# Weight products by blocks, attention tiles spread among them, and the next tile's projection spread over the router groups, on eight cores

## The chip, the cores and the metric

The kernel runs on the 8 NeuronCores of one Trainium2 chip, each with its own sequence of the batch (4096 tokens of 1024 features) and its own copy of all weights; the cores exchange nothing. The time is device microseconds of the slowest core.

## The reference, cut to what matters

```python
x = x + attn(layernorm(x))        # norm over the 1024 features
x = x + ffn(layernorm(x))

def attn(x):                      # channel attention: 8 heads of 16 channels
    qkv = rmsnorm(x) * norm_weight @ w_qkv.T
    q, k = l2norm over tokens(q, k)
    out = softmax(q @ k.T per head, 16 x 16) @ v
    return out @ w_out.T

def ffn(x):
    Q, K = x @ W_Q.T, x @ W_K.T
    out = branch(Q, K, V_fwd, W_fwd, U_fwd) \
        + alpha_bi * branch(Q @ W_inv.T, K @ W_inv.T, W_inv_exp, V_inv, U_inv)
    return out @ W_O.T

def branch(Q, K, V, W, U):        # 8 experts of rank 64
    prod = (Q @ V) * cumsum over tokens(K @ W)
    weights = softmax(gelu(Q @ router_w1.T + b1) @ router_w2.T + ...)
    return (prod * weights) @ U.T / token_number
```

The attention's 16 x 16 matrices need sums over all tokens of a core, so no ffn tile can start before the last attention tile.

## The kernel before, in words

Everything lies with features on the 128 partitions and tokens along the free axis, in 8 tiles of 512 tokens. The program is written as one list of operations; a planner (`_Plan`, from line 53) gives each engine its operations in the order of the list and puts in the semaphore waits that the data need. **The order of the list is therefore the order on each engine.** PSUM has 8 banks, which `bank()` (L412) hands out in rotation, leaving out pinned ones; a matmul into a bank waits until the last reader of that bank is done. Products leave PSUM through `evac`, which takes ScalarE (ACT) and VectorE (DVE) in turn. Weight loads are cast from f32 to bf16 by DMAs on GpSimd's queue (POOL, at most 14 on their way); plain f32 loads and the stores are on SyncE's (SP).

**Stage 1, the weights.** The ffn's matrices are multiplied out once, so that a tile needs only the four products RF, RI (router), XV, YW and the output matrix UW. A *group* is 8 matmuls of 128x128 by 128x512 into one bank and one evacuation. `xvf` (8 groups), `rf` (16) and `hmat` (16) need W_Q; `xvf` reads all of Vf and one block of W_Q per group, and Vf, W_Q (8 blocks) and R1T (2 halves) are loaded in this order. The QKV weight `wg` comes on SP's queue; between the two halves of `rf` DVE scales it, copies it, PE averages it (`bm`), and DVE centres it into `wq`.

**Stage 2, attention and the rest of the weights.** For each tile t: `a_front` squares x on ACT (one operation of 4096 columns), PE projects x to q, k, v (32 matmuls of 385 columns, into four pinned banks), DVE adds the squares (three operations), and PE sums them over the partitions (8 matmuls of one column). `a_mid` makes the scale from the sums (4 copies and 3 small operations on DVE, Ln and Exp on ACT) and evacuates q, k, v with it. `a_back` adds q and k to two Gram matrices (pinned banks G1, G2) and stores v. Between them lie 8 groups of `ri`, `xvi`, `wiy2`, `ywf` or `ywi`: two before `a_mid`, two before `a_back`, four after it; tiles 6 and 7 have none. Then come the attention's softmax, beside `uw` groups, its output matrix WAT, the first ffn tile's projection and norm, the other `uw` groups and `bw`.

**Stage 3, eight ffn tiles** (`tile`, L859). `proj(s+1)`: 8 matmuls of WAT by v, each in a bank of its own and followed by a DVE addition to x (`ybuf`), every second by a square on ACT. Then 16 router groups on yn, each with a Gelu on ACT and, after the next group, 4 matmuls of 8 columns (`logits`); `tree`, `stats` and `center` for the next tile's norm are issued at groups 3 and 10. Then the gate's softmax (DVE and ACT), 8 pairs of groups YW and XV with a scan, a copy and two or three multiplications on DVE, and 8 output groups of 9 matmuls.

Of the kernel before, what the change touches and what calls it, by code (L numbers as in the profile page):

```python
# [236 lines left out]
def _host_prep(inp):  # L237
# [8 lines left out]
    w["WQ"] = _blocks(g["L0_ffn_W_Q"], 128)  # L246
# [45 lines left out]
def build_program():  # L292
# [27 lines left out]
    XV = fix("XV", 8192, BF16)  # L320
    YW = fix("YW", 8192, BF16)
# [3 lines left out]
    vfm = fix("vfm", T, BF16)  # L325
    WAT = fix("WAT", 1024, BF16)
# [57 lines left out]
    wg = at("wg", 3072, F32, X + 40 * K)  # L384
# [13 lines left out]
    sb16 = at("sb16", 1024, BF16, uw_off + 6176 + 8192)  # L398
# [4 lines left out]
    wg16 = at("wg16", 3072, BF16, X + 32 * K)  # L403
# [92 lines left out]
    def evac(out, in_, scale=None):  # L496
        flip[0] ^= 1
        if flip[0]:
# [32 lines left out]
    cast(Vf(), "Vf", 0, 4096)  # L531
    for a in range(8):
        cast(WQ(a * 1024, (a + 1) * 1024), "WQ", a * 1024, (a + 1) * 1024)
    cast(R1T(0, 4096), "R1T", 0, 4096)
    dma("sync", wg(), dw["wqkv"])
    cast(R1T(4096, 8192), "R1T", 4096, 8192)
# [3 lines left out]
    cast(identb(), "ident", 0, 128)  # L540
    cast(wout(), "wout", 0, 1024)
    cast(R2T(), "R2T", 0, 64)
# [4 lines left out]
    dw["x"] = dx  # L547


    def group(dst, lhs, rhs, scale=None):  # L550
        b = bank()
        for k in range(8):
            mm(b(), lhs(k), rhs(k), k == 0, k == 7)
        evac(dst, b(), scale)
# [7 lines left out]
    def xvf(a):  # L562
        group(row(XV, a, 0), lambda k: blk(WQ, a, k), lambda k: row(Vf, k, 0, 512, 512))

    def rf(a, hf):
        group(row(RF, a, hf * 512), lambda k: blk(WQ, a, k),
              lambda k: R1T(hf * 4096 + k * 512, hf * 4096 + (k + 1) * 512))

    def hmat(a, hf):
        def rhs(k):  # L570
            v = WQ(hf * 4096, (hf + 1) * 4096)
            ap = v.ap.rearrange("p (a k n) -> p a k n", a=4, k=8)[:, :, k, :]
            return _V(ap, v.iv)
        group(row(Hm, a, hf * 512), lambda k: blk(WinvT, a, k), rhs)

    def ri(a, hf):
        group(row(RI, a, hf * 512), lambda k: row(Hm, k, a * 128, 128),
              lambda k: R1T(hf * 4096 + k * 512, hf * 4096 + (k + 1) * 512))
# [18 lines left out]
    def uw(a, hf):  # L597
        group(row(UW, a, hf * 512), lambda k: blk(U, a, k), wot(hf),
              alpha() if a >= 4 else None)

    def bw(hf):
        group(biasW(hf * 512, (hf + 1) * 512), lambda k: bTb(k * 128, (k + 1) * 128),
              wot(hf), asc())

    for a in range(8):
        xvf(a)
    for a in range(8):
        rf(a, 0)


    for c in range(8):
        vts(wg(c * 384, (c + 1) * 384), wg(c * 384, (c + 1) * 384), gamma(c, c + 1), ALU.mult)
    vcopy(wg16(), wg())
    bm = bank()
    for c in range(8):
        mm(_V(bm().ap[:, 0:384], bm().iv), onesD(), wg16(c * 384, (c + 1) * 384), c == 0, c == 7)
    wq3 = wq().re("p (c n) -> p c n", c=8)
    vtt(_V(wq3.ap[:, :, 0:384], wq3.iv), wg().re("p (c n) -> p c n", c=8),
        _V(bm().ap[:, 0:384].unsqueeze(1).broadcast_to([128, 8, 384]), bm().iv), ALU.subtract)
    vset(_V(wq3.ap[:, :, 384:386], wq3.iv), 1.0 / 1024.0)  # L620

    for a in range(8):
        rf(a, 1)


    G1 = bank(pin=True)
    G2 = bank(pin=True)
    qn = [0]
    held = {}

    def a_front(t):
        xb = xbs[t % 3]
        act(sq16(), xb(), AF.Square)
# [8 lines left out]
        s3 = sqt()  # L642
        vtt(s3, sq16(0, 1024), sq16(1024, 2048), ALU.add)
        vtt(s3, s3, sq16(2048, 3072), ALU.add)
        vtt(sb16(), s3, sq16(3072, 4096), ALU.add)
        for j in range(4):
            b = bs[j]
            for h in range(2):
                mm(_V(b().ap[:, 385:386], b().iv),
                   sb16(h * 512 + j * 128, h * 512 + (j + 1) * 128), onesD(0, 1),  # L650
                   False, h == 1, loose=True)
        held[t] = bs

    def a_mid(t):
        bs = held[t]
# [18 lines left out]
    def a_back(t):  # L674
        tiles = held.pop(t)
        b = bank()
# [10 lines left out]
    loadx(0)  # L687
    loadx(1)
    loadx(2)
    for a in range(8):  # L690
        hmat(a, 0)
        hmat(a, 1)
    for a in range(8):
        cast(Winv(a * 1024, (a + 1) * 1024), "Winv", a * 1024, (a + 1) * 1024)
    cast(Wiy(), "Wiy", 0, 4096)
    a_front(0)
    for a in range(8):
        ri(a, 0)
        if a == 1:
            a_mid(0)  # L700
        if a == 3:
            a_back(0)
    loadx(3)
    for a in range(8):
        cast(WK(a * 1024, (a + 1) * 1024), "WK", a * 1024, (a + 1) * 1024)
    a_front(1)
    for a in range(8):
        ri(a, 1)
        if a == 1:
            a_mid(1)  # L710
        if a == 3:
            a_back(1)
    loadx(4)
    a_front(2)
    for a in range(8):
        xvi(a)
        if a == 1:
            a_mid(2)
        if a == 3:
            a_back(2)  # L720
    cast(Wf(), "Wf", 0, 4096)
    loadx(5)
    a_front(3)
    for a in range(8):
        wiy2(a)
        if a == 1:
            a_mid(3)
        if a == 3:
            a_back(3)
    loadx(6)  # L730
    a_front(4)
    for a in range(8):
        ywf(a)
        if a == 1:
            a_mid(4)
        if a == 3:
            a_back(4)
    dma("sync", y0(), dx[:, 0:4096])
    loadx(7)
    cast(WOT(0, 4096), "WOT", 0, 4096)  # L740
    cast(WOT(4096, 8192), "WOT", 4096, 8192)
    for a in range(8):
        cast(U(a * 1024, (a + 1) * 1024), "U", a * 1024, (a + 1) * 1024)
    a_front(5)
    for a in range(8):
        ywi(a)
        if a == 1:
            a_mid(5)
        if a == 3:
            a_back(5)  # L750
    dma("sync", y1(), dx[:, 4096:8192])
    a_front(6)
    a_mid(6)
    a_back(6)
    a_front(7)
    a_mid(7)
    a_back(7)
# [3 lines left out]
    act(temp(), temp(), AF.Exp)  # L761
    g1 = G1()
# [4 lines left out]
    bk = bank()  # L767
# [6 lines left out]
    act(rkb(), bk1, AF.Sqrt)  # L774
    vts(ssq(), ssq(), 1e-12, ALU.max)
# [13 lines left out]
    for a in range(2, 4):  # L789
        uw(a, 0)  # L790
        uw(a, 1)
# [7 lines left out]
    def proj(s):  # L799
        y = ybuf[s % 3]  # L800
        for c in range(8):
            b = bank()
            mm(b(), WAT(c * 128, (c + 1) * 128), vfm(s * 512, (s + 1) * 512), True, True)
            yc = y(c * 512, (c + 1) * 512)
            vtt(yc, yc, b(), ALU.add)
            if c % 2:
                act(sqB((c - 1) * 512, (c + 1) * 512), y((c - 1) * 512, (c + 1) * 512), AF.Square)
# [36 lines left out]
    proj(0)  # L844
    tree(0)
    for a in range(4, 8):
        uw(a, 0)
        uw(a, 1)
# [4 lines left out]
    bw(0)  # L853
    bw(1)
# [4 lines left out]
    def tile(s):  # L859
# [6 lines left out]
        if not last:  # L866
            proj(s + 1)
# [11 lines left out]
        pend = None  # L879
        for g in range(16):  # L880
# [17 lines left out]
        l4 = lg().ap[:, 0:64].rearrange("p (b e) -> p b e", b=4)  # L898
        vtt(lgS().re("p (b e) -> p b e", b=4), _V(l4, lg().iv),
            _V(rb().ap.unsqueeze(1).broadcast_to([128, 4, 16]), rb().iv), ALU.add)  # L900
        unpin(lg)
        l8 = lgS().re("p (g e) -> p g e", e=8)
        vred(mxS(), l8, mx=True)
        vtt(l8, l8, _V(mxS().ap.unsqueeze(2).broadcast_to([128, 8, 8]), mxS().iv), ALU.add)
        act(lgS(), lgS(), AF.Exp)
        vred(smS(), l8)
        vrecip(smS(), smS())
        vtt(smS().re("p (b f) -> p b f", f=2), smS().re("p (b f) -> p b f", f=2),
            _V(nv(s * 4, s * 4 + 4).ap.unsqueeze(2).broadcast_to([128, 4, 2]), nv().iv), ALU.mult)
        vtt(l8, l8, _V(smS().ap.unsqueeze(2).broadcast_to([128, 8, 8]), smS().iv), ALU.mult)  # L910
        vcopy(wx().re("p (e r) -> p e r", r=8),
              _V(lgS().ap.unsqueeze(2).broadcast_to([128, 64, 8]), lgS().iv))
        if not last:
            rstd(s + 1)
# [14 lines left out]
        for k in range(8):  # L929
# [11 lines left out]
            vcopy(init, _V(cu.ap[:, 511:512], cu.iv))  # L941
            bx = bank()
# [3 lines left out]
            if k == 1:  # L946
# [71 lines left out]
```

How the kernel before makes its waits and increments, by code:

```python
    def program(self, name, eng, sems):  # L172
        for op in self.ops[name]:
            for d in op.waits:
                eng.wait_ge(sems[d.dsem or d.eng], d.val)
            inst = op.emit(eng)
            if op.dsem is not None:
                inst.then_inc(sems[op.dsem], 16)
            elif op.needed:
                inst.then_inc(sems[name], 1)
# [813 lines left out]
        @block.sync  # L994
        def _(eng):
            P.program("sync", eng, sems)
            for key, op in P.slot_last.items():
                if key[0] == "sync":
                    eng.wait_ge(sems[key], op.val)
```

## Time and profile before

| | |
|---|---|
| time, median of 3 runs | 1007.71 us (1006.7 to 1008.58) |
| profiled execution: time / span of its slowest core | 1007.49 / 1005.9 us |
| spans of the 8 cores | 1000.0 to 1005.9 us |
| busy: PE, DVE, ACT | 89%, 49%, 24% |
| chain that ended last | PE 79%, DVE 8%, ACT 6%, issue 4%, DMA 3% |

The profile shows the slowest core. The device time is 1.6 us longer than its span. A busy PE is not PE at its full pace: the same matmul of 512 columns takes twice the time where the granted clock is halved.

### The profile page before, as it was taken

To read this page: it belongs to the slowest core of one execution; us is meant where nothing else is said; L and a number is where in the kernel's file an instruction comes from. 1 tells how busy PE (TensorE), PEld (TensorE's weight loads), DVE (VectorE), ACT (ScalarE), POOL (GpSimd) and SP (SyncE) were. 2 spreads that over 40 slices of the span, in tenths; PEclk is the share of its full clock that TensorE was granted. 3 is DMA by queue.
4 is the path that set the end of the run, shared out by engine and by line. 5 is a ranking of instruction groups with operands and counts; after the bars stand their busy time and mean duration, and the time that the engine had idled before them with its cause. 6 is when DMAs were issued, how large, how long until landed. Compare 5 with 4: busy or idle time off the path is not lost.

```text
span 1005.9 us, 12232 instructions; the slowest of 8 cores (1000.0 to 1005.9 us)
## 1 busy us (share of the span) xinstructions
PE 897.2 (89%) x4604; PEld 411.6 (41%) x4604; DVE 496.5 (49%) x692; ACT 242.5 (24%) x325; POOL 32.6 (3%) x65
## 2 busy tenths in 40 slices
PE   3679888888779699999989989998998998999998
PEld 1234344444344244344434434444443443444443
DVE  0041333223327927736754772673675377275064
ACT  0011223223334440132043023104203302311310
POOL 4000300020000000000000000000000000000000
PEclk9789999999879899989989999999999999999999
DMA  9975791459600200310130040022013002002002
GB/s 144 190 126 83 100 169 26 63 86 194 160 12 11 84 1 1 114 54 1 53 115 1 1 167 1 2 83 85 1 42 126 1 1 84 1 1 84 1 1 84
DMA packets 20793, 64.19 MB, mean 64 GB/s; under 512 B 3584, under 2 KB 3840, under 8 KB 17536
## 3 DMA queue, kind: packets, MB, share of 16 engines
q0 software_dynamic: 8784, 28.10, 17.9%
q1 hardware_dynamic: 11952, 35.31, 9.4%
q8 instruction: 38, 0.62, 0.2%
q14 instruction: 19, 0.16, 0.1%
HBM read 74.72 MB, written 16.78 MB: 91 GB/s over the span
## 4 chain that ended last, share of the span: by engine, by line
PE 79%; DVE 8%; ACT 6%; issue 4%; DMA 3%; POOL 0%; DVEq 0%; ACTq 0%; POOLq 0%
PE pb L436 77%; DMA R1T<-R1T 3%; ACT sq L450 3%; DVE sqt L457 2%; PE pb L434 2%; DVE ybuf L457 1%; DVE P L457 1%; ACT hb L450 1%; DVE sb L457 1%; ACT L450 1%; DVE sqB L457 0%; POOL WQ L427 0%; DVE qkv L470 0%; DVE nvar L457 0%; DVE wg L470 0%
## 5 line engine op out<-in xcount | busy, mean ns | idle before, releaser
L436 PE MATMUL pb<-yn,RF 128*128 128x512 bf16 x512 | 129.9, 408 | 3.2 <-DVE ybuf L457 3.2
L436 PE MATMUL pb<-P,UW 128*128 128x512 bf16 x512 | 123.5, 379 | 2.2 <-DVE P L457 1.8
L450 ACT ACTIVATE hb<-pb,r1b 128x512 bf16<-128x512 f32 x128 | 87.1, 687 | 145.9 <-PE pb L436 145.8
L436 PE MATMUL pb<-yn,XV 128*128 128x512 bf16 x512 | 120.9, 379 | 0.0
L436 PE MATMUL pb<-yn,YW 128*128 128x512 bf16 x512 | 120.9, 379 | 0.0
L436 PE MATMUL pb<-yn,RI 128*128 128x512 bf16 x512 | 117.8, 378 | 0.0
L457 DVE TENSOR_TENSOR ybuf<-ybuf,pb 128x512 f32<-128x512 f32 x128 | 81.2, 684 | 46.9 <-PE pb L436 46.8
L450 ACT ACTIVATE sqB<-ybuf 128x1024 f32<-128x1024 f32 x32 | 33.8, 1057 | 254.2 <-DVE ybuf L457 250.9
L938 DVE TENSOR_TENSOR_SCAN cum<-one,carry,pb 128x512 f32<-128x512 f32 x64 | 81.8, 1278 | 23.9 <-PE pb L436 23.7
L436 PEld LDWEIGHTS pb<-P,UW 128*128 128x128 bf16 x512 | 50.0, 98 | 66.7 <-issue 8.0
L436 PEld LDWEIGHTS pb<-yn,XV 128*128 128x128 bf16 x512 | 50.1, 98 | 60.4
L436 PEld LDWEIGHTS pb<-yn,RF 128*128 128x128 bf16 x512 | 48.6, 102 | 62.4 <-issue 21.1
L436 PEld LDWEIGHTS pb<-yn,YW 128*128 128x128 bf16 x512 | 49.2, 98 | 56.6
L436 PEld LDWEIGHTS pb<-yn,RI 128*128 128x128 bf16 x512 | 45.0, 97 | 45.6
L457 DVE TENSOR_TENSOR rst<-pb,rst 128x512 f32<-128x512 f32 x8 | 5.5, 692 | 109.9 <-ACT rst L450 109.9
L434 PE MATMUL pb<-R2T,hb 128*128 128x8 bf16 x512 | 31.5, 167 | 27.8 <-ACT hb L450 27.8
L434 PEld LDWEIGHTS pb<-R2T,hb 128*128 128x128 bf16 x512 | 31.0, 98 | 59.7 <-issue 34.2
L457 DVE TENSOR_TENSOR cum<-cum,pb 128x512 f32<-128x512 f32 x64 | 44.0, 688 | 14.1 <-PE pb L436 11.9
L434 PE MATMUL pb<-wq,xb 128*128 128x385 bf16 x256 | 45.2, 335 | 0.0
L457 DVE TENSOR_TENSOR P<-cum,pb 128x512 bf16<-128x512 f32 x64 | 42.2, 680 | 0.0
L436 PE MATMUL pb<-R1T,Hm 128*128 128x512 bf16 x128 | 31.9, 410 | 6.6 <-DVE qkv L470 6.6
L450 ACT ACT_TABLE_LOAD x18 | 23.1, 1283 | 55.2 <-PE pb L436 39.7
(142 smaller groups left out, 803.7 us busy)
## 6 DMA issues: line engine op xcount, KB each, us to landing
ybuf<-xT SPq DMA_DIRECT2D x8, 2048.0 KB, 8.8
outT<-ybuf SPq DMA_DIRECT2D x64, 256.0 KB, 2.1
xb<-xT POOLq DMA_DIRECT2D x8, 1024.0 KB, 17.0
WQ<-WQ POOLq DMA_DIRECT2D x8, 256.0 KB, 17.5
R1T<-R1T POOLq DMA_DIRECT2D x2, 1024.0 KB, 36.6
WinvT<-WinvT POOLq DMA_DIRECT2D x8, 256.0 KB, 39.1
Winv<-Winv POOLq DMA_DIRECT2D x8, 256.0 KB, 11.2
WK<-WK POOLq DMA_DIRECT2D x8, 256.0 KB, 29.6
```

The lines of the kernel that those rows point to most:

```text
L434: return e.matmul(out.ap, lhsT.ap, rhs.ap, start=start, stop=stop, skip_group_check=True)
L436: return e.matmul(out.ap, lhsT.ap, rhs.ap, start=start, stop=stop)
L450: P.add("scalar", lambda e: e.activation(out.ap, in_.ap, func, **kw), rd=rd, wr=[out.iv])
L457: P.add("vector", lambda e: e.tensor_tensor(out.ap, a.ap, b.ap, op), rd=[a.iv, b.iv], wr=[out.iv])
L938: return e.tensor_tensor_scan(cu.ap, one.ap.broadcast_to([128, 512]), by().ap, init.ap, ALU.mult, ALU.add)
```

## The change

- **Loads.** W_Q is laid out by rows of its own; it and the first half of R1T come in 8 alternating blocks, then the second half of R1T and Vf in 4 blocks each, then `wg` (now on POOL's queue), the transposed W_inv, Vix, and the first three x tiles.
- **`eight`** computes RF's two halves and XV's first as eight groups at once: the loop over the blocks k is outside, that over the 8 banks inside, and all eight banks are evacuated at the end.
- The work on `wg` stands between `hmat` groups. wg, wg16 and a second `sb` buffer get other places.
- **Attention tiles** are cut into `squares(t+1)` (four squares of 1024 columns and the three additions, among the groups of tile t), `project(t)` (old `a_front` without the squares, and `a_mid`, with nothing in between) and `gram(t)` (old `a_back`, after the third group). 64 groups are dealt out: 16 before tile 0, then 8, 8, 8, 4, 4, 3, 3 per tile, 2 + 1 + 1 after tile 7's projection, and 6 beside the attention's softmax.
- All `uw` and `bw` groups are now after it, evacuated by ACT alone.
- **ffn tiles**: `proj(s+1, c)` stands after router group c, `tree` after group 8, `stats` and `center` after group 13; `logits` are two groups behind, the last two after the first YW and the first XV group; the gate's softmax follows them, and its transposition comes after the third YW group.

```diff
-    for a in range(8):
-        xvf(a)
-    for a in range(8):
-        rf(a, 0)
...
+    def eight(dsts, lhs, rhs):
+        bs = [bank() for _ in range(8)]
+        for k in range(8):
+            for a in range(8):
+                mm(bs[a](), lhs(a, k), rhs(k), k == 0, k == 7)
+        for a in range(8):
+            evac(dsts(a), bs[a]())
...
+    for k in range(8):
+        cast(WQ(k * 1024, (k + 1) * 1024), "WQ", k * 1024, (k + 1) * 1024)
+        cast(R1T(k * 512, (k + 1) * 512), "R1T", k * 512, (k + 1) * 512)
...
+    dma("gpsimd", wg(), dw["wqkv"])
...
+    groups(10, [None, None, gain, None, None, means, centre])
+    groups(6, [None, None] + squares(0))
+    grams["q"] = bank(pin=True)
+    grams["k"] = bank(pin=True)
...
+    gaps = [8, 8, 8, 4, 4, 3, 3]
+    for t in range(8):
+        project(t)
+        dmas(t)
+        if t == 7:
+            break
+        pre = squares(t + 1)
+        if gaps[t] == 8:
+            groups(8, [None, None, lambda: gram(t), None] + pre)
+        else:
+            groups(gaps[t], [pre[0], pre[1], lambda: (gram(t), pre[2](), pre[3]())])
+    groups(2)
...
+    groups(1)
+    gram(7)
...
+    groups(1)
+    bk = bank(pin=True)
     bk1 = _V(bk().ap[:, 0:128], bk().iv)
     mm(bk1, onesF(), tA(), True, True)
-    for a in range(2):
-        uw(a, 0)
-        uw(a, 1)
     act(ssq(), ssq(), AF.Sqrt)
     act(rkb(), bk1, AF.Sqrt)
...
     unpin(G1)
     unpin(G2)
-    for a in range(2, 4):
-        uw(a, 0)
-        uw(a, 1)
+    groups(6)
...
-        if not last:
-            proj(s + 1)
...
             act(h, b(), AF.Gelu, bias=r1b(j, j + 1))
-            if g == 3 and not last:
-                tree(s + 1)
-            if g == 10 and not last:
-                stats(s + 1)
-                center(s + 1)
-            if pend is not None:
-                logits(*pend)
-            pend = (f, j, h)
-        logits(*pend)
+            if not last:
+                if g < 8:
+                    proj(s + 1, g)
+                elif g == 8:
+                    tree(s + 1)
+                elif g == 13:
+                    stats(s + 1)
+                    center(s + 1)
+            if len(pend) == 2:
+                logits(*pend.pop(0))
+            pend.append((f, j, h))
...
+            if k == 0:
+                logits(*pend[0])
+            elif k == 2:
+                transposed()
             bx = bank()
...
             vtt(cu, cu, bx(), ALU.mult)
-            if k == 1:
-                transposed()
+            if k == 0:
+                logits(*pend[1])
+                softmax()
```

## Rows read from the trace of the kernel before

**Rows 1.** The page: the span, and the busy time of PE.

```profile
span 1005.9 us, 12232 instructions; the slowest of 8 cores (1000.0 to 1005.9 us)
...
PE 897.2 (89%) x4604; PEld 411.6 (41%) x4604; DVE 496.5 (49%) x692; ACT 242.5 (24%) x325; POOL 32.6 (3%) x65
```

**Rows 2.** Windows: us; busy PE, PEld, DVE, ACT, POOL; granted clock, DMA.

```profile
420.14:505.30 85.16, 80.51 (x417) 36.41 (x416) 50.24 (x64) 20.16 (x27) 0.00 (x0) 0.96 0.13 50
...
925.94:1002.70 76.76, 75.16 (x405) 34.49 (x403) 28.99 (x48) 14.30 (x20) 0.00 (x0) 1.00 0.08 29
...
435.60:505.30 69.70, 68.58 (x369) 31.72 (x368) 37.82 (x51) 12.70 (x19) 0.00 (x0) 1.00 0.06 24
```

**Rows 3.** Timeline, start of an ffn tile: start, us, operation, [idle before].

```profile
420.41 5.47 DVE L457 TENSOR_TENSOR ybuf<-ybuf,pb 128x512 f32<-128x512 f32 x9 [1.25 <-PE pb L436]
...
422.44 3.61 PE L436 MATMUL pb<-yn,RF 128*128 128x512 bf16 x16 [0.41 <-DVE ybuf L457]
...
425.98 2.29 DVE L457 TENSOR_TENSOR ytm<-ybuf 128x2048 f32<-128x2048 f32 x1
...
427.05 1.28 ACT L450 ACT_TABLE_LOAD   x1
...
429.17 0.25 PE L434 MATMUL pb<-R2T,hb 128*128 128x8 bf16 x4 [3.12 <-ACT hb L450]
...
429.28 3.57 PE L436 MATMUL pb<-yn,RF 128*128 128x512 bf16 x8
```

**Rows 4.** Timeline of the same tile, from its router groups to the scans.

```profile
443.00 1.89 PE L436 MATMUL pb<-yn,RI 128*128 128x512 bf16 x8
...
444.83 1.89 PE L436 MATMUL pb<-yn,RI 128*128 128x512 bf16 x8
...
451.06 4.42 DVE L457 TENSOR_TENSOR sqB<-ybuf,pb 128x4096 f32<-128x4096 f32 x1
...
459.47 0.24 PE L434 MATMUL pb<-R2T,hb 128*128 128x8 bf16 x4 [0.85 <-ACT hb L450]
...
459.60 1.89 PE L436 MATMUL pb<-yn,YW 128*128 128x512 bf16 x8
...
463.66 0.43 DVE L461 CAST wx<-lgS 128x512 bf16<-128x512 f32 x1
...
472.39 1.28 DVE L938 TENSOR_TENSOR_SCAN cum<-one,carry,pb 128x512 f32<-128x512 f32 x1 [0.59 <-PE pb L436]
```

**Rows 5.** DMA issues and timeline of the start.

```profile
Vf<-Vf POOLq DMA_DIRECT2D x1, 1024.0 KB, 10.5
...
15.26 13.87 PE L436 MATMUL pb<-Vf,WQ 128*128 128x512 bf16 x56 [15.26 <-DMA WQ<-WQ]
...
33.89 0.53 POOL L427 DMA_DIRECT2D R2T<-R2T  x1 [5.75 <-DMA WQ<-WQ]
...
40.52 16.61 PE L436 MATMUL pb<-R1T,WQ 128*128 128x512 bf16 x64 [3.45 <-DMA R1T<-R1T]
...
79.58 27.79 PE L436 MATMUL pb<-WQ,WinvT 128*128 128x512 bf16 x128
```

**Rows 6.** Timeline of one attention tile, from its squares to the next tile's.

```profile
132.94 3.62 ACT L450 ACTIVATE sq<-xb 128x4096 bf16<-128x4096 bf16 x1
...
140.70 0.34 PE L434 MATMUL pb<-onesD,sb 128*128 128x1 bf16 x8 [1.32 <-DVE sb L457]
...
147.80 5.30 PE L436 MATMUL pb<-R1T,Hm 128*128 128x512 bf16 x16 [3.29 <-DVE qkv L470]
...
159.74 3.62 ACT L450 ACTIVATE sq<-xb 128x4096 bf16<-128x4096 bf16 x1
```

**Rows 7.** Timeline between the attention and the first ffn tile.

```profile
301.72 1.28 ACT L450 ACT_TABLE_LOAD   x1
...
305.50 0.35 DVE L491 SCALAR_TENSOR_TENSOR simS<-pb,ssq,rkb 128x128 f32<-128x128 f32 x1
...
340.04 4.98 PE L436 MATMUL pb<-yn,RF 128*128 128x512 bf16 x16 [0.69 <-DVE ybuf L457]
```

More of the change, by code:

```diff
@@ L494, in build_program, with evac @@
     flip = [0]
-    def evac(out, in_, scale=None):
+    def evac(out, in_, scale=None, eng=None):
         flip[0] ^= 1
-        if flip[0]:
+        if flip[0] if eng is None else eng == "scalar":
             if scale is None:
@@ L547, in build_program, with group @@
     dw["x"] = dx
-    def group(dst, lhs, rhs, scale=None):
+    loadx(0)
+    loadx(1)
+    loadx(2)
+    cast(identb(), "ident", 0, 128)
+    def group(dst, lhs, rhs, scale=None, eng=None):
         b = bank()
@@ L595, in wot, with uw, bw, squares @@
         return lambda k: WOT(hf * 4096 + k * 512, hf * 4096 + (k + 1) * 512)
-    def uw(a, hf):
+    def uw(a, hf, eng=None):
         group(row(UW, a, hf * 512), lambda k: blk(U, a, k), wot(hf),
-              alpha() if a >= 4 else None)
-    def bw(hf):
+              alpha() if a >= 4 else None, eng)
+    def bw(hf, eng=None):
         group(biasW(hf * 512, (hf + 1) * 512), lambda k: bTb(k * 128, (k + 1) * 128),
-              wot(hf), asc())
-    for a in range(8):
-        xvf(a)
-    for a in range(8):
-        rf(a, 0)
[L611 to L627, printed above, removed]
+              wot(hf), asc(), eng)
     qn = [0]
     held = {}
-    def a_front(t):
+    grams = {}
+    def squares(t):
         xb = xbs[t % 3]
-        act(sq16(), xb(), AF.Square)
+        s3 = sqt()
+        def sq(i):
+            act(sq16(i * 1024, (i + 1) * 1024), xb(i * 1024, (i + 1) * 1024), AF.Square)
+        def s0():
+            sq(0)
+            sq(1)
+        def s1():
+            sq(2)
+            vtt(s3, sq16(0, 1024), sq16(1024, 2048), ALU.add)
+        def s2():
+            sq(3)
+            vtt(s3, s3, sq16(2048, 3072), ALU.add)
+        def s4():
+            vtt(sb16[t % 2](), s3, sq16(3072, 4096), ALU.add)
+        return [s0, s1, s2, s4]
+    def project(t):
+        xb = xbs[t % 3]
         bs = []
@@ L732, in build_program, with gain, means @@
[L732 to L741, printed above, removed]
+    bgain = {}
+    def gain():
+        for c in range(8):
+            vts(wg(c * 384, (c + 1) * 384), wg(c * 384, (c + 1) * 384), gamma(c, c + 1),
+                ALU.mult)
+        vcopy(wg16(), wg())
+    def means():
+        bgain["b"] = bm = bank(pin=True)
+        for c in range(8):
+            mm(_V(bm().ap[:, 0:384], bm().iv), onesD(), wg16(c * 384, (c + 1) * 384),
+               c == 0, c == 7)
@@ new lines, in build_program, with groups @@
+    eight(lambda a: row(XV, a, 0), lambda a, k: row(WQ, k, a * 128, 128),
+          lambda k: row(Vf, k, 0, 512, 512))
+    todo = [(hmat, a, hf) for a in range(8) for hf in range(2)]
+    todo += [(ri, a, hf) for hf in range(2) for a in range(8)]
+    todo += [(xvi, a) for a in range(8)]
+    todo += [(wiy2, a) for a in range(8)]
+    todo += [(ywf, a) for a in range(8)]
+    todo += [(ywi, a) for a in range(8)]
+    done = [0]
+    def groups(n, between=()):
+        between = list(between)
+        for i in range(n):
+            f, *args = todo[done[0]]
+            done[0] += 1
+            f(*args)
+            if i < len(between) and between[i] is not None:
+                between[i]()
+        for f in between[n:]:
+            f()
@@ L796, in build_program, with proj @@
     cast(sel(), "sel", 0, 1024)
-    def proj(s):
+    def proj(s, c):
         y = ybuf[s % 3]
[L801 to L807, printed above, removed]
+        b = bank()
+        mm(b(), WAT(c * 128, (c + 1) * 128), vfm(s * 512, (s + 1) * 512), True, True)
+        yc = y(c * 512, (c + 1) * 512)
+        vtt(yc, yc, b(), ALU.add)
+        if c % 2:
+            act(sqB((c - 1) * 512, (c + 1) * 512), y((c - 1) * 512, (c + 1) * 512), AF.Square)
     def tree(s):
@@ L852, in build_program @@
     apply(0)
-    bw(0)
-    bw(1)
+    for a in range(5, 8):
+        uw(a, 0, "scalar")
+        uw(a, 1, "scalar")
+    bw(0, "scalar")
+    bw(1, "scalar")
     rbe = rb()
@@ new lines, in softmax @@
+        def softmax():
+            l4 = lg().ap[:, 0:64].rearrange("p (b e) -> p b e", b=4)
+            vtt(lgS().re("p (b e) -> p b e", b=4), _V(l4, lg().iv),
+                _V(rb().ap.unsqueeze(1).broadcast_to([128, 4, 16]), rb().iv), ALU.add)
+            unpin(lg)
+            l8 = lgS().re("p (g e) -> p g e", e=8)
+            vred(mxS(), l8, mx=True)
+            vtt(l8, l8, _V(mxS().ap.unsqueeze(2).broadcast_to([128, 8, 8]), mxS().iv), ALU.add)
+            act(lgS(), lgS(), AF.Exp)
+            vred(smS(), l8)
+            vrecip(smS(), smS())
+            vtt(smS().re("p (b f) -> p b f", f=2), smS().re("p (b f) -> p b f", f=2),
+                _V(nv(s * 4, s * 4 + 4).ap.unsqueeze(2).broadcast_to([128, 4, 2]), nv().iv), ALU.mult)
+            vtt(l8, l8, _V(smS().ap.unsqueeze(2).broadcast_to([128, 8, 8]), smS().iv), ALU.mult)
+            vcopy(wx().re("p (e r) -> p e r", r=8),
+                  _V(lgS().ap.unsqueeze(2).broadcast_to([128, 64, 8]), lgS().iv))
+            if not last:
+                rstd(s + 1)
```

179 lines of the change are left out of this document (63 added, 116 removed).

## The prediction

> **What bounds the kernel now.** I read the page first, then windows over the ffn tiles, then the timeline of one tile, of the start, of one attention tile and of the stretch between. The page shows PE busy for 89% of the span [rows 1]; the next-busiest, DVE, is at 49%. So PE sets the time, and the question is how much of PE's time is waiting or is work at the lower clock. The windows give this per tile: 85.16 us at granted clock 0.96 where a projection precedes the router, 76.76 in the last tile, which has none, although a projection is only 8 matmuls [rows 2].
>
> The timeline of that tile shows where 8 us go [rows 3]. The eight projection matmuls fill eight banks at once, and DVE empties them one by one (nine additions in 5.47; PE idle 0.41). ACT stands behind the squares, then loads Gelu's table (1.28), and the first `logits` wait 3.12 us for the first Gelu. After that idle time the clock is granted at its lower level, 1.2 GHz: the next eight matmuls take 3.57 us where later ones take 1.89 as listed (their last one's drain included). At the end of the router the last `logits` wait 0.85 for their Gelu [rows 4]. In between a router group with its `logits` takes 1.83 (443.00 to 444.83). A matmul at full clock is 0.216: 27.79 for 128 [rows 5], 1.73 per group.
>
> The start is bound by loads [rows 5]: first matmul at 15.26, RF's first at 40.52, `hmat` at 79.58. In an attention tile [rows 6] PE waits 1.32 for the added squares and 3.29 for the evacuated q, k, v, then runs 16 matmuls in 5.30 that take 3.46 at full clock. The tile repeats after 159.74 - 132.94 = 26.80 us.
>
> **Part 1, the start.** Vf, the queue's first DMA, lands 10.5 us after its issue, so at about 12 of the span; the 2 MiB of W_Q behind it are all in at 33.89, when POOL gets the slot of its last block, beside the 1.5 MiB of wg on SP's queue [rows 5]. That is 3.5 MiB in 21.9 us, 6.2 us per MiB. The first eight groups now need W_Q and half of R1T, 3 MiB, and nothing else comes before: the first in at about 12, two more 12.4 later, 24.5. Each block is worked on as it lands, so 8 matmuls (1.7) remain: 26.2. POOL's 0.53 per issue is hidden: 16 issues take 8.5 us and the data 20. The other 128 matmuls take 16 x 1.73 = 27.7; their 2 MiB are in at 37, before the second product needs its last block. Eight banks emptied together by two engines cost about 0.6 at each of the three ends, 2 in all. `hmat` starts at 56 instead of 79.58: **23.5 gained**. Low end: data at 6.2 us per MiB from the first issue on, 3.5 us earlier. High end: the 3 MiB come no sooner than W_Q's last block did (33.9), 9.4 later. I take the middle, as W_Q's rate is the nearest row. Moving wg to POOL's queue puts 1.5 MiB (9 us at most) ahead of W_inv, needed from 56 on; its first block is then in at 37 + 9 + 2 = 48.
>
> The Trainium skill (DMA: Bandwidth & Descriptors, "Anatomy of one DMA") fits a GpSimd DMA as 2.0 us plus bytes over 436 GB/s. By it the 3 MiB would be in at about 11, PE's own 13.8 us of work would bind instead, and the sum below would be some 8 us less. Vf's 10.5 us, where it gives 4.4, speak against it here.
>
> **Part 2, attention to the first router group**, now 340.04 - 79.58 = 260.5 us [rows 5, 7]. PE's work in it at full clock: 64 groups plus 18 of `uw` and `bw`, 82 x 1.73 = 141.9. An attention tile's own work is 26.80 - 1.32 - 3.29 - (5.30 - 3.46) - 8 x 1.73 = 6.5 [rows 6], eight times 52. Projection, statistics, WAT and the averages of wg, moved in here, are 22 matmuls of up to 512 columns, 4.7 at most. Together 198. What could be late:
> - *The squares* lie a tile ahead. Four pieces on ACT (3.62 as one) and three additions go between evacuations; in the tiles with 3 groups (5.2 for these and 6.5 for the tile's own work until the sums are needed, 11.7) ACT's list is 3.62 and six evacuations of about 0.6, the pace of DVE's additions from PSUM in [rows 3], its nearest row: 7.3. Hidden; if not, about 1 us in two tiles.
> - *The scale and q, k, v*: nothing now stands before their chain, and PE has two groups (3.46) in two other banks before it reuses a projection bank. Today the wait is 3.29 because two groups' evacuations come first and the third group is the one stopped. So the chain is under 3.29 and hidden; 0 to 0.5 a tile.
> - *The softmax*: the six groups beside it take the banks in rotation; counting from the first allocation, the second of them gets G1's bank, which is read last at 305.50 + 0.35, 4.1 us after the table load began [rows 7]. Eight matmuls cover 1.73 of it: 2 us of stall taken (0 to 4).
> - *Loads*: from 85 on about 13 MiB are still to come, 81 us at 6.2, and each is needed at least 10 us after it can be in (nearest: Wf and the x tile of the sixth attention tile). 0 taken, 10 as the bad end.
> - *The first norm*: 8 groups (13.8) cover DVE's additions and tree, 8 more cover centring and scaling (4.42 each, [rows 4]) with three small steps.
> Sum 200: **60.5 gained**, 62 to 47.
>
> **Part 3, the ffn tiles**, 1002.70 - 340.04 = 662.7 now. New tile: 16 router groups x 1.83 = 29.3; projection 8 x 0.216 = 1.7, statistics 0.9; the rest as now, 505.30 - 459.60 = 45.7 [rows 2, 4]. That is 77.6; I add 0.2 (below). The last tile drops its two waits for Gelu, 76.76 to 75.4. 7 x 77.8 + 75.4 = 620: **42.7 gained**. What covers the removed waits: the first `logits` now stand two groups and two projection matmuls (3.9) behind the first group, while table and Gelu take 2.1 (427.05 to 429.17). A projection's addition on DVE has 1.83 per group and needs 0.6. `tree`, four additions of which the first is the longest (2.29, [rows 3]), has from group 8 to 13, 9.1 us.
>
> What is late next: `center` (4.42, [rows 4]) is now issued three groups later, ends some 7 us after group 13, and stands before the first scan on DVE; behind this scan come the gate's small operations with ACT's table load, about 4.4 until `wx` is done (from the last `logits`, 459.7, to 464.1 today). So the second scan starts about 3.4 late against PE, and `transposed` after the third YW waits 0.2. DVE idles 0.59 before each scan today and has no weighing in the first two pairs, so it catches up by the fifth. Low end 0, high end 2.5 a tile, if it does not.
>
> **Sum.** 1005.9 - 23.5 - 60.5 - 42.7 = 879.2 span; 1.6 lie around it in the profiled execution (1007.49), which is 0.2 under the median: 881 us.
>
> **Rivals.**
> - *Loads keep setting the pace in front.* For it: RF's first product, too, waited for its load, at 40.52 [rows 5], and 14 transfers in flight may land nearly together, so that the blocks gain nothing. Against: POOL waited 5.75 for W_Q's last block alone [rows 5]; they land apart. Price: 9.4 from the start, up to 10 later: 898 as middle.
> - *DVE is late through the tile.* For it: the 3.4 above, with PE soon short of banks. Against: 50.24 us of DVE work in 77.8. If the lateness stays to the end, PE waits it out before the output groups: 7 x 3.4 = 24, 905.
> - *The spreading does not do what it says*: the first Gelu, behind table load and squares, still stops PE, with the lower clock after it. 4.6 of the 7.4 per tile come back: 7 x 4.6 = 32, 913.
> - *Slower: the clock.* Its place is the whole span behind the start. PE would have about 850 us of work with hardly a pause on all cores. If part of it were granted 1.2 GHz, each us of work at that level costs about one more (3.57 against 1.89 for eight, [rows 3, 4]). 127 us part 881 from no change, so it decides from 15% of the work on; with a fifth, 1050. Against it: 69.70 us without a stop ran at 1.00 [rows 2], and in the traces the lower level follows idle time. The Trainium skill (TensorE: Matmul & The Clock Gate, Part 1) tells of a peak-current limit that takes a die to 13/16 of the clock under dense matmuls on three of its cores; by it the sum would be about 1075. That row, with eight cores at work, does not bear it out.
>
> **How the numbers follow.** Forecast (872 to 893) 0.62; loads 0.17; DVE 0.12; spreading 0.05; clock 0.04. Predicted 881. Low: 879.2 less 3.5, 2, 2 (tiles without the 0.2) and some of the eight-bank stops, 868 with a core whose loads come early. High: the cases up to 913 but for the clock; 868 to 912 leaves out about 0.1 to 0.15. A measurement of this kernel can tell about 0.2% from no change. All cases but the clock are faster by far more: 0.95 faster, 0.04 slower, 0.01 the same.
>
> **What would show it.** Right: `hmat` near 56, RF's first router matmul near 256, tiles of 77.5 to 78 at clock 1.00, no wait of `logits` for Gelu over 0.5. Wrong: first product past 30 (loads); PE waiting for P or `wx` by over 1 us a tile (DVE); tiles over 80 with idle PE in the first groups (spreading); clock under 0.95 without idle time before it.

## The result and the profile after

The changed kernel takes 894.39 us (median of 4 runs, 894.2 to 894.55), the kernel before 1008.14 beside it: ratio 0.8871, 95% interval 0.8855 to 0.8886. Forecast were 881 and 868 to 912. The profiled execution's slowest core has a span of 892.8 us, 13.6 over the span that was summed up. Single runs in which one half of the chip was disturbed are left out of all ranges below; where they leave no firm time of the kernel before, no ratio is given.

The page of the changed kernel, its span, busy times and granted clock (answering to [rows 1]):

```profile
span 892.8 us, 12338 instructions; the slowest of 8 cores (888.5 to 892.8 us)
...
PE 860.6 (96%) x4604; PEld 403.9 (45%) x4604; DVE 493.7 (55%) x683; ACT 247.1 (28%) x358; POOL 40.0 (4%) x79
...
PEclk9999999999999999999999999999999999999999
```

PE issues the same 4604 matmuls and is busy 36.6 us less (897.2 to 860.6), since with a granted clock of 1.00 nearly throughout hardly any of them runs at the lower one; the other 76.5 of the 113.1 us were idle time. The list of PE's waits says where most of the idle time lies that is left (releaser: us in total, times, longest):

```profile
PE pb L439 <- DMA R1T<-R1T: 17.1, 6, 10.4
PE pb L439 <- DVE lgS L460: 8.4, 7, 1.2
PE pb L439 <- DVE P L460: 1.8, 8, 0.2
PE pb L439 <- DVE simS L494: 1.3, 1, 1.3
```

Two lines carry it: the first product's loads, and a wait for `lgS`, once in each of seven tiles, that the prediction had not named. The timeline of the start (answering to [rows 5]):

```profile
10.41 3.57 PE L439 MATMUL pb<-R1T,WQ 128*128 128x512 bf16 x8 [10.41 <-DMA R1T<-R1T]
...
32.59 17.39 PE L439 MATMUL pb<-R1T,WQ 128*128 128x512 bf16 x72 [3.16 <-DMA R1T<-R1T]
49.81 14.07 PE L439 MATMUL pb<-Vf,WQ 128*128 128x512 bf16 x64
63.71 10.52 PE L439 MATMUL pb<-WQ,WinvT 128*128 128x512 bf16 x48
```

The first block is worked on at 10.41, the last at 32.59, forecast at 24.5. From there to `hmat` it is 31.1 us, where 31.4 were forecast (1.7 + 27.7 + 2), so the lateness of `hmat`, 63.71 instead of 56, comes from the loads. That the 31.1 fits so well is luck in part. The 136 matmuls behind the last block run without a stop, so the 2 us for emptying eight banks are not there (some other cores show one stop, of 0.7). In their place the 72 of the second line take 17.2 up to the next line, 1.7 more than 72 x 0.216: from 32 to 36 us, behind the wait of 3.16, the granted clock is 0.59. On the eight cores it starts at 59.4 to 63.7, mean 61.8.

Windows of core 3, from `hmat` to the first router group, then two tiles (us; busy PE, PEld, DVE, ACT, POOL; clock, DMA share, GB/s; answering to [rows 2]):

```profile
63.71:262.27 198.56, 197.23 (x1097) 99.78 (x1096) 103.03 (x174) 85.08 (x137) 19.55 (x37) 1.00 0.68 122
...
346.40:425.27 78.87, 77.41 (x418) 35.87 (x417) 50.77 (x64) 20.09 (x28) 0.00 (x0) 1.00 0.14 54
425.27:504.14 78.87, 77.41 (x418) 35.80 (x417) 50.77 (x64) 20.07 (x28) 0.00 (x0) 1.00 0.14 54
```

198.6 us were forecast as 200; the one wait in it is 1.33 for `simS`, at G1's bank. A tile takes 78.87 instead of 85.16, 77.8 forecast, at granted clock 1.00. Where 1.2 us of it go (timeline of that tile, answering to [rows 4]):

```profile
370.82 4.41 DVE L460 TENSOR_TENSOR sqB<-ybuf,pb 128x4096 f32<-128x4096 f32 x1
...
372.76 1.89 PE L439 MATMUL pb<-yn,YW 128*128 128x512 bf16 x8
...
375.15 1.27 DVE L965 TENSOR_TENSOR_SCAN cum<-one,carry,pb 128x512 f32<-128x512 f32 x1
...
376.78 0.69 DVE L460 TENSOR_TENSOR cum<-cum,pb 128x512 f32<-128x512 f32 x1
377.39 0.21 DVE L460 TENSOR_TENSOR lgS<-pb,rb 128x64 f32<-128x64 f32 x1
...
377.75 0.59 PE L439 MATMUL pb<-yn,YW 128*128 128x512 bf16 x2 [1.19 <-DVE lgS L460]
```

Read it from the bottom. A YW product has no use for `lgS`; the second one only wants a bank. `softmax` has just unpinned `lg`'s bank. Between `lg`'s own request and the second YW group's stand 28 others, four whole rounds of the seven other banks, so that the rotation is back at `lg`'s. Its last reader is the first operation of the gate, which on DVE stands behind the centring (4.41), the first scan and the first multiplication. So PE waits for the whole queue of DVE, in all 7 tiles that centre for a next one: 7 x 1.2 = 8.4.

The books close: 879.2 + 7.7 (start) - 1.4 (Part 2) + 7.4 (Part 3: 627.4 from 262.27 to the last matmul, forecast 620) = 892.9 of 892.8.

### The profile page after: what moved, and what is told of

It is laid out like the page before. It is cut to its first block, busy times and chain, and to the rows that moved or that the text cites. A ratio compares the mean times of both kernels' runs of the same rounds, so it can differ in the third digit from the quotient of the medians.

```text
span 892.8 us, 12338 instructions; the slowest of 8 cores (888.5 to 892.8 us)
## 1 busy us (share of the span) xinstructions
PE 860.6 (96%) x4604; PEld 403.9 (45%) x4604; DVE 493.7 (55%) x683; ACT 247.1 (28%) x358; POOL 40.0 (4%) x79
## 4 chain that ended last, share of the span: by engine, by line
PE 86%; DVE 7%; DMA 3%; issue 2%; ACT 1%; DVEq 0%; POOL 0%; ACTq 0%; POOLq 0%
PE pb L439 80%; PE pb L437 6%; DMA R1T<-R1T 3%; DVE sqB L460 3%; DVE P L460 1%; DVE cum L965 1%; DVE rst L460 1%; ACT rst L453 0%; DVE rst L473 0%; ACT hb L453 0%; DVE lgS L460 0%; DVE carry L464 0%; DVE rkb L491 0%; DVEq L175 0%; DVE ybuf L460 0%
## 5 line engine op out<-in xcount | busy, mean ns | idle before, releaser
L460 DVE TENSOR_TENSOR ybuf<-ybuf,pb 128x512 f32<-128x512 f32 x128 | 86.1, 686 | 127.4 <-PE pb L439 127.4
L439 PE MATMUL pb<-yn,RF 128*128 128x512 bf16 x512 | 120.2, 378 | 0.0
L439 PE MATMUL pb<-R1T,WQ 128*128 128x512 bf16 x128 | 32.9, 417 | 17.1 <-DMA R1T<-R1T 17.1
L460 DVE TENSOR_TENSOR yn<-sqB,rst 128x4096 bf16<-128x4096 f32 x8 | 35.4, 4420 | 0.2 <-DVE sqB L460 0.2
L460 DVE TENSOR_TENSOR sqB<-ybuf,pb 128x4096 f32<-128x4096 f32 x8 | 35.3, 4415 | 0.0
```

The lines of the kernel that those rows point to most:

```text
L439: return e.matmul(out.ap, lhsT.ap, rhs.ap, start=start, stop=stop)
L460: P.add("vector", lambda e: e.tensor_tensor(out.ap, a.ap, b.ap, op), rd=[a.iv, b.iv], wr=[out.iv])
```

## The experiments

Each is the changed kernel with one edit unless said otherwise. Times are medians, compared by difference to 894.39; the changed kernel was not timed beside them. Where a ratio is given, it is to the kernel before beside them. The start of the changed kernel stands untouched in five of the experiments, and in these traces and its own `hmat` starts at a mean of 60.3 to 61.8 over the cores, 61.7 to 64.8 on the latest core. So a difference of 1 to 3 us in the time can come from the start alone, and the traces have to say what it is made of.

**The wait for lgS: the bank or the late centring?** The first experiment leaves DVE's order as it is and only keeps the bank pinned until after the second XV group:

```diff
             vtt(lgS().re("p (b e) -> p b e", b=4), _V(l4, lg().iv),
...
-            unpin(lg)
...
             if k == 0:
                 logits(*pend[1])
                 softmax()
+            elif k == 1:
+                unpin(lg)
```

> The gate's bank (lg) stays pinned until after the second XV group, so that the second YW group gets the bank of a router group that was emptied long before. In the changed kernel PE waits 1.19 us there in each of seven tiles (8.4 us, released by lgS on DVE), and a tile takes 78.87 us. Theory A, the rotation of the banks hands that group the gate's own bank, which DVE reads only behind centring, first scan and first multiplication: the wait goes, about 0.2 of it comes back before the transposition, which still waits for wx; a tile takes about 77.9, the whole about 888 (894.4 less 6 to 8). Theory B, DVE's lateness is the bound and any bank would do: the wait moves to the transposition or to the weighing, a tile stays at 78.5 to 78.9, the whole at 892 to 894.

Measured: 885.54 us (884.66 to 886.13), 8.9 less. From `hmat` to the end the slowest core takes 821.4 us instead of 829.1, so 7.7 are the edit's; the rest lies in the start (`hmat` at 61.73 instead of 63.71), which it does not touch. PE's waits in its profile:

```profile
PE pb L439 <- DMA R1T<-R1T: 14.4, 4, 10.0
PE pb L439 <- DVE P L460: 1.8, 8, 0.2
PE pb L439 <- DVE simS L494: 1.3, 1, 1.3
PE pb L439 <- ACT RF L457: 0.7, 1, 0.7
PE pb L437 <- DVE wx L464: 0.2, 1, 0.2
```

The line of `lgS` is gone, and a tile takes 77.86 and 77.73 (its windows 344.16 to 422.02 and to 499.75): the 77.8 of the forecast, with the 0.2 for `wx` in one tile. DVE's list of operations is the same as before; PE only no longer waits for it.

The second moves the centring instead:

```diff
-                elif g == 13:
+                elif g == 12:
                     stats(s + 1)
                     center(s + 1)
```

> Statistics and centring of the next tile are issued after router group 12 instead of 13; nothing else changes. Theory A (the bank; the gate's softmax stands behind the first scan and its multiplication, which themselves wait for the first YW and XV): centring ends 1.8 us earlier, but the scan can start only 0.4 earlier, when its YW group is done, so the wait of 1.19 shrinks to 0.8 to 0.95; the whole is 892 to 893. Theory B (centring comes too late, as the prediction said): the wait goes altogether, about 886 to 887. If the sums were not ready at group 12, PE would wait before the statistics and the time would rise; in the changed kernel they are ready 2.5 us before.

Measured: 892.57 (892.34 to 893.53), and the wait is still there, 7.4 in 7 times: a group's 1.8 us earlier buys 0.15 per tile, where 0.25 to 0.4 were expected. Its timeline shows why:

```profile
367.87 4.41 DVE L460 TENSOR_TENSOR sqB<-ybuf,pb 128x4096 f32<-128x4096 f32 x1
373.63 1.28 DVE L965 TENSOR_TENSOR_SCAN cum<-one,carry,pb 128x512 f32<-128x512 f32 x1 [1.35 <-PE pb L439]
...
376.13 0.22 DVE L460 TENSOR_TENSOR lgS<-pb,rb 128x64 f32<-128x64 f32 x1
```

DVE now idles 1.35 before the scan, and scan, copy and multiplication still stand between the first YW group and the gate. So the bank is the cause, and the centring adds little to it.

**The start.** By blocks or whole groups: one edit of `eight`, with the same loads and the same matmuls.

```diff
-        for k in range(8):
-            for a in range(8):
+        for a in range(8):
+            for k in range(8):
                 mm(bs[a](), lhs(a, k), rhs(k), k == 0, k == 7)
-        for a in range(8):
             evac(dsts(a), bs[a]())
```

> The first three products are computed group by group again (a bank's eight matmuls one after the other, each bank emptied at its end), with the loads in the order of the changed kernel. Theory A, the block-by-block order hides the first product's work behind the loads: only the first group can follow the blocks, the other seven (12.1 us) come after the last block, less some 2 us for the stops when eight banks are emptied at once, and the clock starts lower: hmat 10 to 15 us later, the whole 904 to 909. Theory B, later loads (the transposed W_inv) bind the start anyway: under 4 us later, 894 to 898.

Measured: 905.83 (905.59 to 905.86), +11.4. PE then stops at every block and keeps all but 7 of the 128 matmuls for after the last one, which comes at the same time (32.54):

```profile
27.43 0.59 PE L439 MATMUL pb<-R1T,WQ 128*128 128x512 bf16 x1 [2.02 <-DMA R1T<-R1T]
32.54 28.84 PE L439 MATMUL pb<-R1T,WQ 128*128 128x512 bf16 x121 [4.53 <-DMA R1T<-R1T]
61.22 13.98 PE L439 MATMUL pb<-Vf,WQ 128*128 128x512 bf16 x64
```

So the blocks land well apart, and working on them as they land is worth about what the forecast took: 49 more matmuls now stand behind the last block, 10.6 us at full clock. The lateness lies in the data alone.

By which measure is the data late? The loads of this start convert f32 to bf16, so that 3 MiB written are 6 MiB read; `wg` is not converted. Moving `wg` to the head of the queue shifts everything by its own price:

```diff
+    dma("gpsimd", wg(), dw["wqkv"])
     for k in range(8):
         cast(WQ(k * 1024, (k + 1) * 1024), "WQ", k * 1024, (k + 1) * 1024)
...
-    dma("gpsimd", wg(), dw["wqkv"])
```

> The changed kernel with the 1.5 MiB of wg (float32, not converted) issued ahead of the blocks of WQ, R1T and Vf on POOL's queue. Theory A, the load's pace goes by bytes read (6 MiB of float32 are read for the 3 MiB that the first product wants, in about 32 us less a start of some 4: 4.5 us per MiB read): hmat starts 1.5 x 4.0 to 4.5 = 6 to 7 us later than the 61.8 us mean of the cores, 68 to 69, and the kernel takes 900 to 902. Theory B, the pace goes by bytes written (8.5 us per MiB written): 1.5 x 8.5 = 12.8 us later, 74 to 75, and 906 to 908.

Measured: 899.34 (898.23 to 900.38), +5.0, less than either figure, and `hmat` at 64.9 to 68.2, mean 66.4. That is 4.6 later than in the changed kernel's trace, and 4.6 to 6.1 later than in the six traces with its start: 3.0 to 4.1 us per MiB of `wg`. Bytes written, at 8.5 us per MiB, would have made it 12.8 later (8.5 is the changed kernel's 22.2 us between its first and last block, for 2.625 MiB written).

The 8.5 prices the needed blocks alone. The queue itself is faster, since later loads already go along. On the changed kernel's core 3 it wrote up to 32.59 us (packets, MB, share of 16 engines):

```profile
q0 software_dynamic: 2726, 3.93, 89.7%
```

These are 3.75 MiB, and the first product needs 3. Between 8 and 32 us the queue wrote 3.47 MB: 7.3 us per MiB written, 3.6 per MiB read.

The third line of the DMA view (GB/s written, 1 us a slice from the span's start) shows both kinds of load one after the other:

```profile
GB/s 0 0 5 197 61 295 270 270 283 172 191 137 131 106 137 204 187 142 86 103 131 188 168 116 136 138 155 157 172 175 202 173 149 109 150 165 164 162 152 156
```

Some 270 to 295 while `wg` passes, some 90 to 200 behind it: a converted MiB takes about twice the time of an unconverted one, which fits its reading twice as much. The size of the packets would be another reason, about 12 KB for `wg` and 1.4 KB for the blocks. But the last loads of the changed kernel's start, from 64 to 70 us, are converted in packets of about 8 KB and keep the lower pace:

```profile
DMA packets 137, 0.99 MB, mean 166 GB/s; under 512 B 16, under 2 KB 16, under 8 KB 17
```

Whether it is the reading or the conversion itself that takes the time, no run separates.

Two smaller suspects of the start, fewer transfers under way at once, and the ten small loads out of the way:

```diff
-N_DSEM = {"sync": 12, "gpsimd": 14}
+N_DSEM = {"sync": 12, "gpsimd": 6}
```

> At most 6 instead of 14 loads of the POOL queue are on their way at once. In the changed kernel the last block of the first product was there at 32.6 us on the slowest core, where 24.5 was forecast, though more than 3 MiB had been moved by then. Theory A, the loads behind it share the DMA engines and HBM with the blocks that are needed now: the block comes at 27 to 30, hmat starts 3 to 5 us earlier, the whole is 889 to 892. Theory B, the rate of these blocks is what it is, each DMA engine works its own list in order: the first product is not earlier (within 1 us), and the whole is the same or, with less in flight, slower by 0 to 10 us.

```diff
-    small(gamma, "gamma")
...
-    small(eb, "eb")
...
+    dma("gpsimd", gamma(), dw["gamma"])
     dma("gpsimd", wg(), dw["wqkv"])
...
     loadx(0)
+    for dst, name in ((temp, "temp"), ...):
+        dma("gpsimd", dst(), dw[name])
```

> The ten small loads (4 to 64 KB, partly in pieces under 512 B) go to the POOL queue, gamma before wg and the others behind the first x tile, so that nothing but W_Q's and R1T's blocks is loaded at the start. Theory A, the small pieces hold the DMA engines while the first blocks come (in the changed kernel 78 GB/s from 4 to 8 us, 137 in the same window of the kernel before): first matmul 1 to 3 us earlier than 10.4, last block 2 to 5 earlier, the whole 889 to 892. Theory B, they cost the blocks next to nothing: first product within 1 us, the whole within 1 us of 894.4.

Measured: 892.25 (890.86 to 892.35) and 891.57 (890.29 to 891.8); `hmat` starts at a mean of 59.1 in both, 2.7 earlier than in the changed kernel's trace and 1.2 earlier than in the earliest of the six with its start. Each is a small gain, neither is the 7.7. With six under way fewer later loads go along: the slowest core has its last block at 28.39, when the queue has written 3.36 MiB and not 3.75. In the second experiment the first block is there at 6.65 to 9.25 on the eight cores, where the changed kernel has it at 8.40 to 10.66, and this gain is kept up to `hmat`.

**The attention tiles.** The squares put back, as one operation at the head of the projection with the additions behind:

```diff
         xb = xbs[t % 3]
+        act(sq16(), xb(), AF.Square)
...
+        vtt(s3, sq16(0, 1024), sq16(1024, 2048), ALU.add)
+        vtt(s3, s3, sq16(2048, 3072), ALU.add)
+        vtt(sb(), s3, sq16(3072, 4096), ALU.add)
...
-        return [s0, s1, s2, s4]
+        return [lambda: None] * 4
```

> The squares of an attention tile are one ACT operation and three additions at the head of its own projection again, not in pieces a tile ahead. Theory A: PE waits for the added squares before the eight matmuls of one column, 1.3 us in each of eight tiles as in the kernel before; the whole is 10 longer, 903 to 906. Theory B, something else in the tile covers it (its own first groups or a shorter list on ACT): 894 to 897.

Measured: 911.68 (910.91 to 913.66), +17.3, more than either figure. PE's waits:

```profile
PE pb L437 <- DVE sb16a L460: 6.7, 4, 2.9
PE pb L437 <- DVE sb16b L460: 6.7, 4, 2.9
```

13.4 in eight waits, against 8 x 1.32 = 10.6 in [rows 6]: six stand at 1.15 to 1.32 as there, but in the last two tiles, ahead of which only three groups lie, it is 2.88 each. Behind the first of these two the clock falls, behind the second it does not:

```profile
207.70 0.34 PE L437 MATMUL pb<-onesD,sb16a 128*128 128x1 bf16 x8 [2.88 <-DVE sb16a L460]
207.90 7.03 PE L439 MATMUL pb<-Wf,WK 128*128 128x512 bf16 x24
```

24 matmuls take 7.03, where the 24 behind a wait of 1.32 take 5.34 (99.10 us, same trace): 1.7 more. From `hmat` to the first router group it is 214.9 us instead of 198.6; waits and clock make up 15.1 of these 16.3.

The scale and the evacuation of q, k, v put back behind two groups:

```diff
+        held[t] = bs
+
+    def scaled(t):
+        bs = held[t]
         for j in range(4):
             vcopy(stat(2 * j, 2 * j + 2), ...
...
-            groups(8, [None, None, lambda: gram(t), None] + pre)
+            groups(8, [None, lambda: scaled(t), lambda: gram(t), None] + pre)
```

> The scale and the evacuation of q, k, v stand behind the first two groups after the projection again; squares stay a tile ahead. Theory A: their four banks stay taken, the third group waits 3.3 us for them as in the kernel before, and the matmuls after it run at the lower clock (1.85 more): 3.3 to 5.1 us in each of eight tiles, the whole 920 to 936, most of it by this one placement. Theory B, the chain is short enough now that the squares are out of the way: 0 to 1 us a tile, 894 to 902.

Measured: 930.12 (929.25 to 931.95), +35.7. The waits are back at the size of [rows 6], and the clock with them:

```profile
PE pb L439 <- DVE qkv L473: 22.3, 7, 3.7
...
PE pb L439 <- ACT qkv L453: 3.4, 1, 3.4
```

```profile
129.32 3.57 PE L439 MATMUL pb<-R1T,Hm 128*128 128x512 bf16 x8 [3.29 <-DVE qkv L473]
132.68 0.31 PE L437 MATMUL pb<-identb,qkv 128*128 128x128 bf16 x1
132.79 0.53 PE L439 MATMUL pb<-qkv 128*128 128x256 bf16 x2
```

The profiled execution (931.95) takes 237.3 us from `hmat` to the first router group, 38.7 more. 25.7 of them are idle. Most of the other 13.0 are matmuls at 1.2 GHz (3.57 for eight instead of 1.89): the lower clock follows six of the eight waits and costs 1.4 to 2.8 each time. Per tile the wait costs 3.2 and what follows it 1.6.

**The ffn tiles.** The projection back ahead of the router, all eight at once; `logits`, `tree` and centring stay:

```diff
+        if not last:
+            for c in range(8):
+                proj(s + 1, c)
...
-                if g < 8:
-                    proj(s + 1, g)
-                elif g == 8:
+                if g == 8:
                     tree(s + 1)
```

> The eight projections of the next tile stand together ahead of the router again; logits stay two groups behind, everything else as in the changed kernel. Theory A, the burst is what stopped the router (eight banks emptied one by one, ACT behind the squares and the table load): the first Gelu is done some 9 us after the first projection, the first logits stand at 7.3, so PE waits 0.4 and about 1.8 in each of seven tiles and perhaps runs some matmuls at the lower clock: 2.2 to 5 us a tile, the whole 910 to 930. Theory B, logits two groups behind are enough and the spreading adds nothing: 894 to 897.

Measured: 902.07 (901.1 to 902.32), +7.7, between the two. The waits say that two things moved at once:

```profile
PE pb L437 <- ACT hb L453: 9.8, 7, 1.4
PE pb L439 <- DVE ybuf L460: 2.5, 6, 0.4
```

The old waits for the first Gelu and for the additions return, the first of them shorter (1.40 and 0.41 per tile), but the wait for `lgS` is gone, for the eight requests of banks now come before `lg`'s and the second YW group gets another bank. The tile is 80.01, to be set against the 77.8 of the first experiment, not against 78.87: the spreading itself is worth 2.2 us per tile, 14.7 in all from `hmat` to the end of the slowest core (836.0 against 821.4). And a wait of 1.40 is not followed by the lower clock, as one of 3.12 was in [rows 3].

**Do the parts add?** The kernel before, with the changed kernel's tiles alone:

> The kernel before with the feed-forward tiles of the changed kernel alone (projection one product behind each router group, tree, statistics and centring a tile ahead, logits as in the changed kernel); loads, first product and attention as before. Theory A, the parts of the gain stand by themselves: Part 3 went from 662.7 to 627.4 us, so 1008.1 - 35.3 = 973 (970 to 977), a tile of 78.9 with the same 1.2 us wait for lgS, and the first router product still at about 340 - 83 = 257 + 80 us as in [rows 1]'s kernel. Theory B, the tiles are only that short because the first two stages leave DVE and ACT without arrears: tiles of 81 or more, 985 to 1000.

Measured: 973.56 (971.43 to 974.18) beside 1007.41, ratio 0.9663 (0.9647 to 0.9678). Its tiles have the same wait as the changed kernel's:

```profile
377.82 1.89 PE L436 MATMUL pb<-yn,YW 128*128 128x512 bf16 x8 [1.20 <-DVE lgS L457]
```

The tiles give 33.9 by themselves (35.3 by the traces), and the two other parts the remaining 973.56 - 894.39 = 79.2 (15.9 at the start and 61.9 in Part 2 by the traces, 77.8). To within 1.5 us nothing is given back between the stages.

**All that was found, together.**

```diff
-    unpin(G1)
-    unpin(G2)
     groups(6)
+    unpin(G1)
+    unpin(G2)
```

with `lg`'s bank of the first experiment, the centring at group 12, the small loads behind the first x and six semaphores.

> The changed kernel with five small edits together: lg's bank unpinned after the second XV product, the Gram banks unpinned after the next six groups, centring one group earlier, the ten small loads behind the first x on POOL's queue, six semaphores for POOL's queue instead of fourteen. Theory A, what each removes is idle time of PE that nothing else takes over: 885.5 (lg's bank alone) - 1.3 (Gram bank) - 2.8 (small loads), the six semaphores sharing the same start: 880 to 882. Theory B, the start's small gains were scatter between chips and the Gram wait moves to another bank: 884 to 886.

Measured: 879.27 (879.15 to 880.52, 5 runs) beside 1007.41, ratio 0.8734 (0.8722 to 0.8747): 15.1 us faster than the changed kernel, a little more than expected. Page and waits:

```profile
PE 857.9 (98%) x4604; PEld 402.9 (46%) x4604; DVE 493.4 (56%) x683; ACT 247.0 (28%) x358; POOL 45.3 (5%) x89
```

```profile
PE pb L439 <- DMA R1T<-R1T: 13.2, 5, 9.6
PE pb L439 <- DVE P L460: 1.8, 8, 0.2
PE pb L439 <- ACT RF L457: 0.7, 1, 0.7
PE pb L437 <- DVE wx L464: 0.3, 1, 0.3
```

The waits for `simS` and `lgS` are gone. What idles is the start; the rest of the span is PE's own work at full clock, and a gain beyond the start has to come out of the matmuls.

## Why the prediction was right or wrong, point by point

- **That PE's idle time is what goes, and the lower clock with it: right**, and shown for each part by putting it back (17.3 for the squares, 35.7 for the scale, 14.7 for the spreading, 11.4 for the blocks). Squares and scale, if their costs add, are 53.0 of the 61.9 that Part 2 gave; the remaining 9 were not put back one by one.
- **Part 1: mechanism right, one term mis-sized.** The step is "3.5 MiB in 21.9 us, 6.2 us per MiB": it took `wg`'s 1.5 MiB, not converted, for as dear as W_Q's 2 MiB, which are 4 MiB read. Counted by bytes read, the same row gives 21.9 / 5.5 = 4.0 us per MiB, so the two MiB behind the first are 16.0 and not 12.4: 3.6 of the lateness. Measured are 4.2 (by 10.41 two blocks are in, 0.75 MiB read, and the other 5.25 take 22.2): 0.8 more for these four. And the first MiB, taken as in at 12, is by that pace in at 10.41 + 1.25 x 4.2 = 15.7: 3.7 more. 3.6 + 0.8 + 3.7 = 8.1 is the way from 24.5 to 32.59. Both prices count the needed bytes alone; the queue had written some 0.75 MiB more in either kernel (3.92 MB by 33.89 before, 3.93 MB by 32.59 after). Of the slow first MiB the small loads are a part, 2.7 at most by their experiment; the rest was not separated. The high end given (9.4 later, W_Q's last block in the old order) was nearer than the middle that was chosen. The rest of the term (1.7 + 27.7 + 2) came out, but not as argued: the 2 for the eight banks were not there, and 1.7 at the lower clock, which was not in the sum, stood in their place. That POOL's issues are hidden held.
- **The Trainium skill's fit** (DMA: Bandwidth & Descriptors, "Anatomy of one DMA"), by which the 3 MiB would have been in at about 11 (an estimate from that page's figures), was weighed and put aside; the 32.59 bears that out.
- **Part 2: right**, 198.6 for 200. Counting the rotation of banks found the one wait in it, 1.33 for a forecast of 2. Loads, `sb` and q, k, v took nothing from PE.
- **Part 3: right but for a wait that was not named.** The step is "What is late next": that the centring and the first scan delay the gate on DVE was right, but whom this delays was sought among the readers of `wx`, where the forecast was 0.2. The first to wait is the second YW group, for the bank which the gate's first operation reads: 1.19 per tile, 7.4 over the sum. The banks were counted in Part 2 and not here. With the bank out of the way the tile is the 77.8 of the sum, and the `wx` wait 0.2, in one tile.
- **Rivals.** *Loads*: half of it happened. Its sign, a first product past 30, was met (32.59), and so was most of its price at the start (7.7 of 9.4), though not by its mechanism of blocks that land together; no load was late afterwards. *DVE late through the tile*: not so; DVE catches up, and PE waits for P only 0.2 per tile. *Spreading does nothing*: refuted by its own experiment. *Clock*: 1.00 in the windows shown from 63.71 on, and 0.998 to 1.00 as the mean of each of the eight cores at work, with PE 96% busy on the slowest. So the peak-current limit of the Trainium skill (TensorE: Matmul & The Clock Gate, Part 1) does not show in the runs that are compared here.
- **Range.** 894.39 is 1.4 above the likeliest case's own range (872 to 893) and well inside 868 to 912. The errors of Parts 1 and 3 had the same sign and did not cancel. Of the signs of being right two came (tiles at clock 1.00, no `logits` waiting for Gelu) and three did not: `hmat` near 56 (63.71), the first router matmul near 256 (262.27), tiles of 77.5 to 78 (78.87). The time is in the range because the range left room for such misses.

## What to carry to other kernels

When work is reordered around a rotating pool of buffers, count the requests from a pinned one to the place where it is let go: whoever asks next gets it, and waits for its last reader's whole queue. Keeping it pinned for two requests more cost nothing here and gave 7.7 us. Price converting loads by what they read, and take the rate from a row in which the same kinds of transfer are counted in the same unit.

## What the runs showed of the hardware that was not expected

- On eight cores at once the loads that convert f32 to bf16 took about 3.6 us per MiB read, 7.3 per MiB written (3.47 MB from 8 to 32 us); an unconverted one ahead of them 3.0 to 4.1 per MiB. The blocks that PE waited for came at 8.5 per MiB written, as later loads of the same queue went along.
- Ten small loads on another queue beside 6 MiB of reads: without them `hmat` started 1.2 to 2.7 us earlier, and the time was 2.8 shorter. Six transfers under way instead of fourteen gave 2.1. The second has fewer later loads go along with the needed blocks (0.36 MiB instead of 0.75), the first does not (0.81 MiB by its last block, at 30.01), so they seem to act through different things; together they left the start at a mean of 57.9, 1.1 earlier than each alone, which is within the scatter of the start.
- With the squares or the scale put back, idle time of 2.9 to 3.7 us before a matmul was followed by work at 1.2 GHz in seven of nine cases, at a further 1.4 to 2.8 us; idle time of 1.2 to 2.1 us was not. Such idle time cost more than its length.
